# Fused dense stage of a graph network: roots, reciprocals and moments in another order on VectorE and ScalarE

**Profiler page.** The page is one execution under the profiler, slowest core; times in us unless marked ns, Lnnn a source line. Parts: engine busy times, 40 slices in busy tenths (PEclk is TensorE's granted clock), DMA queues, the critical chain, the costliest instruction groups (busy, mean ns, idle before and its releaser), DMA issues. The chain is left out here.

```text
span 4616.9 us, 66287 instructions
## 1 busy us (share of the span) xinstructions
PE 3296.0 (71%) x15560; PEld 1995.1 (43%) x15560; DVE 3263.2 (71%) x10235; ACT 2624.9 (57%) x7608; POOL 2803.0 (61%) x2767
## 2 busy tenths in 40 slices
PE   0444389688887699967979999498846559973332
PEld 0444344577776243424643343155522235553331
DVE  3555378788888588876867888589968768863332
ACT  2666445588888577754756777356667725530000
POOL 4677762588887677756877765045577400037776
PEclk9666599899999899988989999799978779975555
DMA  9677399666665566638974544299879947653331
GB/s 350 210 216 216 106 353 341 203 241 241 240 241 198 166 208 214 209 131 263 326 246 128 164 158 158 82 338 328 292 271 342 321 144 225 231 169 99 96 96 53
DMA packets 577718, 994.46 MB, mean 215 GB/s; under 512 B 89389, under 2 KB 173384, under 8 KB 575428
## 3 DMA queue, kind: packets, MB, share of 16 engines
q1 hardware_dynamic: 509476, 851.59, 54.5%
q0 software_dynamic: 65856, 113.13, 9.3%
q10 hardware_dynamic: 2016, 25.69, 1.3%
HBM read 589.06 MB, written 406.83 MB: 216 GB/s over the span
## 5 line engine op out<-in xcount | busy, mean ns | idle before, releaser
L1176 DVE TENSOR_TENSOR conv_logits_leaky<-conv_logits_z,conv_logits_sloped 128x512 f32<-128x512 f32 x784 | 520.0, 688 | 119.9 <-ACT conv_logits_sloped L1110 111.5
L1110 ACT ACTIVATE conv_logits_sloped<-conv_logits_z 128x512 f32<-128x512 f32 x784 | 462.4, 596 | 183.0 <-PE conv_logits_z L1072 124.3
L1451 PE MATMUL conv_aggregate_part<-conv_aggregate_weighed,conv_wlc 128*128 128x512 f32 x784 | 366.0, 611 | 47.4 <-DVE conv_aggregate_weighed L1533 47.3
L1072 PE MATMUL conv_logits_z<-conv_logits_hdT,conv_logits_wsum 128*128 128x512 f32 x784 | 368.2, 613 | 15.3 <-DVE conv_logits_leaky L1176 13.3
L1079 PE MATMUL conv_logits_z<-conv_diffT,conv_logits_wl 128*128 128x512 f32 x784 | 352.9, 593 | 0.0
L761 PE MATMUL node_chain_o<-node_chain_ident,node_chain_biasT 128*128 128x128 f32 x784 | 219.2, 280 | 121.5 <-ACT node_chain_hT L857 119.6
L762 PE MATMUL node_chain_o<-node_chain_wmean,node_chain_hT 128*128 128x128 f32 x1568 | 271.2, 275 | 0.0
L119 POOL DMA_INDIRECT AGG<-gine_edges_rows,idx x196 | 194.9, 995 | 123.5 <-issue 121.0
L1533 DVE TENSOR_TENSOR conv_aggregate_weighed<-conv_aggregate_alpha,conv_diffT 128x512 f32<-128x512 f32 x392 | 253.9, 709 | 12.3 <-DMA conv_aggregate_alpha<-ALPHA 12.3
L113 POOL DMA_INDIRECT gat_logits_hs<-H,idx x196 | 217.7, 1111 | 59.9 <-issue 58.0
L1943 PE MATMUL mean_edges_turned<-mean_edges_ident,mean_edges_hs 128*128 128x128 f32 x196 | 54.6, 434 | 278.9 <-DMA mean_edges_hs<-H,idx 278.9
(11 more groups left out here) (296 smaller groups left out, 10357.4 us busy)
## 6 DMA issues: line engine op xcount, KB each, us to landing
conv_aggregate_alpha<-ALPHA SPq DMA_DIRECT2D x392, 256.0 KB, 5.7
HX<-node_chain_hx SPq DMA_DIRECT2D x98, 512.0 KB, 3.1
gine_edges_x<-x SPq DMA_DIRECT2D x98, 256.0 KB, 4.0
AGG<-gine_edges_zero ACTq DMA_DIRECT2D x14, 1792.0 KB, 38.2
S<-gine_edges_x SPq DMA_DIRECT2D x98, 256.0 KB, 2.8
gine_mlp_h<-S SPq DMA_DIRECT2D x98, 256.0 KB, 4.0
gine_mlp_agg<-AGG SPq DMA_DIRECT2D x98, 256.0 KB, 5.0
YT<-gine_mlp_yT SPq DMA_DIRECT2D x98, 256.0 KB
```

Of the source, the lines that this page charges most:

```text
L1072: pe.matmul(z[h][:, :], wsum[:, h * D:(h + 1) * D], hdT[j % 3][:, :], start=True, stop=True).then_inc(z_done[0], 1)
L1110: act.activation(sloped[(H * (2 * j + c) + h) % S][:, :], z[h][:, :], ACT.Copy, scale=SLOPE).then_inc(sloped_made[c], 1)
L1176: dve.tensor_tensor(leaky[H * c + h][:, :], z[h][:, :], sloped[(H * (2 * j + c) + h) % S][:, :], ALU.max).then_inc(leaky_made[c], 1)
L1451: last = pe.matmul(part[n % 2][:, :], g.wlc[:, h * D:(h + 1) * D], weighed[n % 2][:, h, :], start=(h == 0), stop=(h == H - 1))
```

**Timings so far.**

- time, median of 3 (lowest, highest): 4617.67 us (4610.38, 4618.93)
- the profiled execution's own time: 4618.7 us
- its span: 4616.9 us
- PE, DVE, ACT, POOL busy, share of the span: 71%, 71%, 57%, 61%
- the stage `node_chain` in the span: 820 us to 1510 us
- busy in 1000 to 1200 us: PE, DVE, ACT, POOL: 163.9, 176.4, 176.4, 160.9 us
- granted clock in 1000 to 1200 us: 1.00
- share of DMA time, rate in 1000 to 1200 us: 0.69, 241 GB/s

**Computes.**

```python
    x = x + _L0_gnn_ref(h, edge_attr_128, ...)          # ends with a batch norm: scale and shift
    h = jnp.maximum(_layernorm(x, axis=-1), 0.0)
    x = x + _L1_gnn_ref(h, ...)

    # in _L1_gnn_ref, with s, d the edges and a loop for each node
    h = gatv2_conv(x, s, d, Wl1, Wr1, att1, b1)
    h = layer_norm(h, g1, be1)
    h = jax.nn.relu(h + x)
    h2 = gatv2_conv(h, s, d, Wl2, Wr2, att2, b2)
    h2 = layer_norm(h2, g2, be2)
    return h2 + h
```

**Modification.** VectorE: the reciprocals `rstd` of the two later norms become steps of their own (`invert(0)`, `invert(1)`); the first stands between the layer norm's reciprocal and its shift, the second between the statistics and the moments, which are now a step of their own as well. ScalarE: the roots of the two later norms become steps of their own; the first stands behind the ReLU, the second behind the layer norm's root, which stands directly behind the second squares instead of behind the second copy of the transposed rows. The second copy becomes the last step of a turn. `invert` and `shifts` of the class `Norm` were there before; `scales` calls one and then the other. The number and shape of all instructions stay.

```diff
--- before.py
+++ after.py
@@ -817,13 +817,17 @@
                     dve.tensor_tensor(hx[n % HXR][:, :, 1, :], rows[n % 2][:, :, :], beta[:, 1, :, :], ALU.add).then_inc(x1b_made, 1)
                     past(dve, h1_made, n + 1 - NR)
                     norm.take_stats(dve, rows[n % 2], n % NR)
-                    norm.moments(dve, n % NR, n + 1)
+
+                def invert(c):
+                    def step(n):
+                        dve.wait_ge(std_made[c], n + 1)
+                        past(dve, scaled_made[c], n - 1)
+                        dve.reciprocal(rstd[c][n % 2][:, :], std[c][n % 2][:, :]).then_inc(rstd_made[c], 1)
+                    return step
 
                 def scale(c):
                     def step(n):
                         k = n % len(scaled[c])
-                        dve.wait_ge(std_made[c], n + 1)
-                        dve.reciprocal(rstd[c][n % 2][:, :], std[c][n % 2][:, :]).then_inc(rstd_made[c], 1)
                         dve.wait_ge(rstd_made[c], n + 1)
                         if c:
                             past(dve, x2_out[k], 16 * (n // OUT))
@@ -840,7 +844,9 @@
                     dve.wait_ge(scaled_made[0], n + 1)
                     dve.tensor_tensor(flat(scaled[0][n % 3]), flat(scaled[0][n % 3]), flat(base[0][n % 4]), ALU.add).then_inc(sum_made, 1)
 
-                sweep(N, [(2, lambda n: norm.scales(dve, n % NR, n + 1)), (0, batch_norm), (5, scale(0)), (1, take_rows), (9, scale(1)), (5, sum_first)])
+                sweep(N, [(2, lambda n: norm.invert(dve, n % NR, n + 1)), (5, invert(0)), (2, lambda n: norm.shifts(dve, n % NR, n + 1)),
+                          (0, batch_norm), (5, scale(0)), (1, take_rows), (9, invert(1)), (1, lambda n: norm.moments(dve, n % NR, n + 1)),
+                          (9, scale(1)), (5, sum_first)])
 
             @block.scalar
             def _(act):
@@ -864,6 +870,10 @@
                         for a in range(SUB):
                             last = act.activation(squares[:, a, :], o[c][n % 2][:, a, :], ACT.Square, accum_out=power[c][n % 2][:, a:a + 1])
                         last.then_inc(squared[c], 1)
+                    return step
+
+                def root(c):
+                    def step(n):
                         act.wait_ge(squared[c], n + 1)
                         past(act, rstd_made[c], n - 1)
                         act.activation(std[c][n % 2][:, :], power[c][n % 2][:, :], ACT.Sqrt, bias=eps[:, :], scale=1.0 / D).then_inc(std_made[c], 1)
@@ -875,8 +885,8 @@
                     past(act, base_made[1], n - 3)
                     act.activation(h2[n % 4][:, :, :], scaled[0][n % 3][:, :, :], ACT.Relu).then_inc(h2_made, 1)
 
-                sweep(N, [(2, normalize), (4, square(0)), (6, relu), (3, copy_turned(0)), (8, square(1)), (7, copy_turned(1)),
-                          (1, lambda n: norm.root(act, n % NR, n + 1, eps))])
+                sweep(N, [(2, normalize), (4, square(0)), (6, relu), (4, root(0)), (3, copy_turned(0)), (8, square(1)),
+                          (1, lambda n: norm.root(act, n % NR, n + 1, eps)), (8, root(1)), (7, copy_turned(1))])
 
 
 class Masks:
```

**After the run.** Change in run time: -0.74%.

| | before | after |
|---|---|---|
| time, median (lowest, highest), 6 runs each on the same chip | 4614.32 us (4610.38, 4618.93) | 4581.24 us (4573.90, 4584.33) |
| ratio after to before, 95% interval | | 0.9926 [0.9917, 0.9936] |
| the profiled execution's own time; its span | 4618.7; 4616.9 us | 4573.9; 4572.1 us |
| one tile of the stage | 540/82 = 6.59 us | 1208.11 - 1201.92 = 6.19 us |

What follows compares the result with a forecast made beforehand. The prediction took no engine as full and VectorE's own sequence, closed through GpSimd, as the bound. It took 0.34 us off some 92 of 98 tiles, 31 us, giving 4586 us, between 4556 and 4602.

Steps and rivals of the forecast that it cites:

- GpSimd's addition holds the shift, and the shift sets the tile: Fused dense stage: VectorE's sequence closed through GpSimd sets the 6.59 us tile; the shift ends just behind GpSimd's addition.
- An earlier shift only stands longer, as the addition that holds it comes no earlier: VectorE's shift: started earlier, it stands until GpSimd's addition ends, growing to about 1 us; ScalarE keeps idle 0.6 us a tile.
- What counts is what leaves VectorE between shift and first sum: VectorE's second scale and first sum release GpSimd's addition; moving reciprocals of 0.16 and 0.15 us out gives the gain.
- 0.34 us a tile, for two reciprocals of 0.16 and 0.15 us and a few hundredths of waits: Gain on VectorE in the fused dense stage: 0.34 us a tile over some 92 of 98 tiles, 31 us.
- If the shift were not held, 57 us or more, to 4560 us: Case of a shift not held back: ScalarE's 0.70 us wait a tile mostly goes, 57 us or more, to 4560 us.
- The slower case, GpSimd's addition ahead of VectorE's first sum: GpSimd's addition starts first and holds back VectorE's first sum: some 0.3 us more a tile, 4645 us; chance of slower 0.04.

**Why the time came out 33 us lower, and where the prediction missed.**

The main cause: two chains of work release the next tile, they ended together before the change, and the change shortened both, so that a tile takes 6.19 us in place of 6.59 us: 37 us in the stage's profile and 33 us in the median.

Both chains begin at VectorE's shift (L173, a product of 128x4 elements with two inputs in SBUF) and lead up to GpSimd's last addition (L710, for the second output). One goes on over VectorE, through two scales to the first sum (`sum_first`). The other goes over ScalarE, through the normalizing ReLU that the shift releases, squares and the second ReLU, to GpSimd's addition in front of the last one (L705). One link more closes the loop: while the last addition runs, the next shift stands, 0.97 us after the change where it takes 0.16 us undisturbed, and ScalarE can't begin the next tile without it. ScalarE and then GpSimd, before:

```profile
1200.15 1.51 ACT L178 ACTIVATE node_chain_hx<-node_chain_rows,node_chain_norm_shift,node_chain_norm_rstd 128x128 f32<-128x128 f32 x4 [0.68 <-DVE node_chain_norm_shift L173]
...
1202.93 0.61 ACT L876 ACTIVATE node_chain_h<-node_chain_scaled 128x512 f32<-128x512 f32 x1
```

```profile
1203.68 1.27 POOL L705 TENSOR_TENSOR node_chain_base<-node_chain_h,node_chain_hx 128x512 f32<-128x512 f32 x1 [0.61 <-ACT node_chain_h L876]
```

And after:

```profile
1202.93 1.50 ACT L178 ACTIVATE node_chain_hx<-node_chain_rows,node_chain_norm_shift,node_chain_norm_rstd 128x128 f32<-128x128 f32 x4 [0.58 <-DVE node_chain_norm_shift L173]
...
1205.31 0.67 ACT L886 ACTIVATE node_chain_h<-node_chain_scaled 128x512 f32<-128x512 f32 x1
```

```profile
1206.12 1.27 POOL L705 TENSOR_TENSOR node_chain_base<-node_chain_h,node_chain_hx 128x512 f32<-128x512 f32 x1 [0.27 <-ACT node_chain_h L886]
```

Counted from the start of the normalizing ReLU, VectorE's first sum began at 4.73 us before the change (1204.88) and at 4.30 us after it (1207.23); L705 ended at 4.80 us before (1204.95) and at 4.46 us after (1207.39). After the change the sum stands for a moment until L705 ends, 0.71 us in place of 0.68, so that 0.40 us of VectorE's 0.43 us count. Either half alone was worth little: with VectorE's order alone the kernel took 4609.3 us beside 4615.8 us before, and with ScalarE's order alone 4613.0 us, an interval that includes no gain.

Point by point:

- *GpSimd's addition holds the shift, and the shift sets the tile.* It held. With the addition replaced by a memset the tile took 5.51 us in place of 6.19; with all additions kept and the shift made by an operation with one input it took 5.97 us, the shift falling from 0.97 to 0.16 us in the middle of the same addition. The Trainium skill states it on "SBUF — State Buffer", section "Who interferes with whom": a VectorE instruction with two SBUF inputs contends with a GpSimd instruction that reads SBUF, not with one that only writes it. The runs agree on both halves: the shift took 0.97 us beside the addition, and the first sum and the memset ran side by side in 0.76 and 0.52 us.
- *An earlier shift only stands longer, as the addition that holds it comes no earlier.* It held: about 1 us a tile was forecast, 0.98 us was measured, and ScalarE's wait stayed at 0.60 us. The earlier root of the layer norm, which took away VectorE's wait of 42.5/82 = 0.52 us a tile, was worth nothing by itself: with that root alone back at the end of ScalarE's turn the kernel took 4581.9 us, against 4581.2 us with it moved.
- *What counts is what leaves VectorE between shift and first sum.* This step was wrong. The forecast followed one chain and put the one through ScalarE at nothing, though the trace of before showed the tie: L705 ended at 1203.68 + 1.27 = 1204.95, and the first sum began at 1204.88. By that step VectorE's order alone should have given some 31 us; it gave 6.5 us, because the sum then started 0.49 us before L705 was through, stood, and took 1.03 us in place of 0.68. That the total came out near the measured one was luck: ScalarE's half of the change took nearly as much from the other chain. The second ReLU started 2.78 us behind the normalizing one before (1202.93 - 1200.15) and 2.38 us after (1205.31 - 1202.93), as the first of the later norms' roots, which waits for the end of the squares, no longer stands in front of it; the ReLU itself took 0.06 us more. This is read from the trace: no run moved that root alone.
- *0.34 us a tile, for two reciprocals of 0.16 and 0.15 us and a few hundredths of waits.* Measured: 0.43 us less on VectorE and 0.40 us a tile. The waits were put too low: before, the scales started 0.20 and 0.18 us behind the start of their reciprocals (1200.49 to 1200.69, 1203.66 to 1203.84), and that is what went, with a few hundredths more.
- *If the shift were not held, 57 us or more, to 4560 us.* Near it: with the one-input shift the kernel took 4564.6 us, 53 us less than before. ScalarE still waited 0.42 us a tile for the shift (35.1 us in 83 waits, 900 to 1400 us), as VectorE, whose batch norm now stood beside the addition, had hardly a wait left (3.4 us in the same stretch).
- *The slower case, GpSimd's addition ahead of VectorE's first sum,* did not come, but it is real: with the last addition cut into four pieces the first sum stood 2.70 us in every second tile, and about half of the 33 us was lost.

**What to carry to other kernels.**

Here a tiny instruction at six times its time (0.97 us against 0.16) was standing, though the profile counts it as busy. Where you see one, look at which instruction of another engine ends a few hundredths before it. When a loop runs through several engines, look for a second chain that ends at the same point before pricing one; if both end together, a change to one pays little until the other is shortened too, and each half tried alone can look worthless (6.5 us and no clear gain here, 33 us together). A wait that goes away is a gain only if what it released was not held by something else as well.

**What was not expected of the hardware.**

VectorE's batch norm, a 128x512 f32 operation with one tensor input and two scalars from SBUF, also stands beside a GpSimd addition: 1.14 us in place of 0.53 us, in the run with the one-input shift. The same section of "SBUF — State Buffer" in the Trainium skill has this operation among those that can take the shared ports with one input; the run agrees. And cutting GpSimd's addition into four instructions did not give VectorE a turn between them each time: its shift got in, its first sum stood for 2.70 us. With VectorE's order alone and the addition whole, the first sum got its turn between two GpSimd additions and took 1.03 us.
